# Graph networks on one core: the projections as chains, products of zeros ahead of them, and products over 128 lanes

## The chip, the core and the metric

The kernel runs on one core of a Trainium2 chip. The metric is device time of one execution in microseconds (us). PE is the engine of the matrix products, with PEld as its loading of weights; DVE and ACT are the vector and the activation engine, POOL issues the indirect DMAs, SP the plain ones.

## What is computed

3125 nodes with 64 features, 50000 edges. Four networks follow one another, each with a residual and a layernorm:

```python
x = _layernorm(x + tag(x, src, dst, edge_weight))      # three layers of two weighted hops
x = _layernorm(x + rgcn(edge_index, x, edge_type_8))   # two layers: h = einsum('nd,rdf->rnf', x, W);
                                                       # segment_sum(h[type, src], dst) + x @ root + bias
x = _layernorm(x + hyper(x, edge_index))               # two layers: x @ W, sum to edges, sum back, bias
x = _layernorm(x + mpnn(x, edge_attr_64, src, dst))    # two layers: relu(concat(h[src], e) @ W_msg + b),
                                                       # segment_sum to dst, relu(concat(h, agg) @ W_app + b) + h
```

## The kernel before, in words

The nodes are held as 25 blocks of 128 rows (`x`, `h64`, `agg`: 128 partitions, 25 x 64 or 25 x 128 values). Records of the edges are sorted by an indirect scatter (POOL, L621 and L642). From them a dense weighted adjacency matrix and two matrices of counts are made and kept in DRAM. Fourteen passes follow:

- Passes 0 to 5 multiply by the dense matrix (`dense_pass`, L797, and `turned_hop`, L821).
- Passes 6 and 7 gather one row of a table per edge (POOL, L663, a ring of four groups of eight tiles) and sum by destination (PE, L902). The counts are made beside them (L922, L924; ACT drains them, L1187 to L1191).
- Passes 8 to 11 multiply by the counts (`hyper_pass`, L873); ACT and DVE turn the counts into floats first (L1253, L1256, L1794); L885 turns the sums back.
- Passes 12 and 13 gather like 6 and 7, and project the edges' attributes beside it (L936, L946).

Between passes the features go through a small weight. There are eight such projections, in seven places: A rgcn1 (before pass 6), B rgcn2 (before 7), C hyper1 (before 8), D hyper2 (before 10), E mpnn1 (before 12), F app1 and mpnn2 (before 13), G app2 (after 13, before the last layernorm and the store of the result). Each goes over five groups of five blocks (NG = 5, GB = 5): five transposes into PSUM (L1004, L1027, L1061), a copy of the turned group to `xT` by ACT (L1216; in B by DVE, L1685 and L1686), five products with `xT`, which holds 64 lanes, as the loaded operand and the weight as the moving one (L1013 with 128 columns; L1040 and L1067 with 512, L1046 and L1071 for the root), and DVE's drain (`drain_products` L1631, `drain_relational` L1668, `drain_beside_counts` L1680). Each matrix product in float32 shows as two instructions in the profile.

`project` (L991) uses one PSUM place for turns and one for products, so that each group waits for the one before. `project_relational` (L1018) already turns group g + 1 before the products of g. A projection starts when the whole of its input is ready (`proj_in`, counted once for each).

What sets the order is written out by hand: each engine has its own list of steps, at L1079 to L1109 for PE, L1281 to L1299 for ACT, L1720 to L1854 for DVE, L566 to L599 for SP and L646 to L666 for POOL, tied by semaphores. SP stores the message table of passes 12 and 13 in one DMA once `table_made` is counted (L587, L588), then loads attributes; the result goes out in two DMAs (L597, L598). `layernorm` (L1644) is eight operations on DVE and one square root on ACT, over all 25 blocks.

## Time and profile before

| | |
|---|---|
| median of 3 runs | 4856.44 us (4855.47 to 4856.53) |
| the profiled execution | 4854.06 us, its span 4852.2 us |
| busy: PE, PEld, DVE, ACT, POOL | 77%, 61%, 30%, 23%, 50% |
| mean granted clock of PE | 0.669 |

The span runs from the first to the last instruction. The granted clock is a share of 2.4 GHz; two levels occur, 1.00 and 0.50. Times in the trace are us from the span's start.

### The profile page before, as it was taken

Reading aid. Unit: us, or ns where it says so; the run is one execution under the profiler, and the core shown is the slowest. Engines: PE = TensorE matmul, PEld = TensorE weight load, DVE = VectorE, ACT = ScalarE, POOL = GpSimd, SP = SyncE. Lnnn points to the kernel's source line nnn. Section 1 sums busy time; section 2 is a strip of 40 time slices with the busy share of each in tenths; the row PEclk is TensorE's granted clock in tenths of the full one; section 3 lists DMA queues with packets and bytes.
Section 4 is the critical chain, followed back from the end, with each engine's and each line's share of the span. In section 5 each row is a group of like instructions: output and inputs, shape, how many; then the busy total and the mean of one; then the engine's idle time right before and its main releaser. Section 6 shows DMA issues by size and latency. Waiting matters only on the chain.

```text
span 4852.2 us, 72971 instructions
## 1 busy us (share of the span) xinstructions
PE 3712.5 (77%) x19714; PEld 2940.2 (61%) x19715; DVE 1438.6 (30%) x4770; ACT 1110.2 (23%) x2169; POOL 2438.3 (50%) x2482
## 2 busy tenths in 40 slices
PE   5500088899999899777777557879997999889996
PEld 4500066688496599555554445654556888778885
DVE  8500088740000100444442433431233222122222
ACT  3200036500000000013452663007441111111111
POOL 0777788777000000177771756740004777557774
PEclk8555589999999899655555555558895555555555
DMA  3300025559878888312233332136562222222222
GB/s 139 72 2 2 2 84 196 171 181 295 278 243 266 317 288 284 116 40 61 70 81 84 91 83 61 26 54 224 194 226 44 52 52 52 32 53 52 52 52 30
DMA packets 439576, 570.54 MB, mean 118 GB/s; under 512 B 262443, under 2 KB 286652, under 8 KB 433820
## 3 DMA queue, kind: packets, MB, share of 16 engines
q1 hardware_dynamic: 358588, 472.40, 30.9%
q0 software_dynamic: 79712, 82.19, 9.2%
q10 hardware_dynamic: 1152, 14.48, 0.7%
q8 instruction: 55, 0.90, 0.1%
q14 instruction: 69, 0.57, 0.0%
HBM read 440.99 MB, written 127.84 MB: 117 GB/s over the span
## 4 chain that ended last, share of the span: by engine, by line
PE 37%; POOL 36%; issue 13%; ACT 5%; DMA 4%; DVE 4%; ACTq 1%; POOLq 0%; SPq 0%; DVEq 0%
POOL arena L663 29%; PE ps L797 11%; POOL records_p L621 8%; PE ps L873 6%; PE ps L759 6%; PE ps L821 5%; DMA arena<-adj 2%; PE ps L1013 2%; ACT arena L1187 1%; PE ps L922 1%; ACT ps L1191 1%; PE ps L1067 1%; PE ps L1040 1%; DVE arena L1354 1%; DMA arena<-table,arena 1%
## 5 line engine op out<-in xcount | busy, mean ns | idle before, releaser
L663 POOL DMA_INDIRECT arena<-table,arena x1664 | 1580.2, 950 | 1082.5 <-DMA table<-arena 532.1
L902 PE MATMUL ps<-arena 128*128 128x64 f32 x3328 | 790.2, 426 | 234.3 <-ACT arena L1234 111.5
L902 PEld LDWEIGHTS ps<-arena 128*128 128x128 f32 x3328 | 733.1, 329 | 317.9 <-issue 306.1
L759 PE MATMUL ps<-arena 128*128 128x256 f32 x1456 | 343.4, 393 | 465.7 <-DVE arena L1543 417.8
L759 PEld LDWEIGHTS ps<-arena 128*128 128x128 f32 x1456 | 279.4, 196 | 530.7 <-issue 493.1
L797 PE MATMUL ps<-arena 128*128 x5000 | 573.0, 278 | 22.2 <-DMA arena<-adj 22.1
L797 PEld LDWEIGHTS ps<-arena 128*128 128x128 f32 x5000 | 569.6, 194 | 26.5 <-DMA arena<-adj 16.0
L642 POOL DMA_INDIRECT records_d<-arena,slot_d x391 | 464.3, 1187 | 121.2 <-issue 118.0
L621 POOL DMA_INDIRECT records_p<-arena,slot_p x391 | 379.5, 971 | 233.2 <-issue 123.1
L652 POOL DMA_DIRECT2D table<-arena x10 | 5.5, 551 | 919.6 <-DVE arena L1673 832.7
L922 PE MATMUL ps<-arena 128*128 128x256 bf16 x728 | 285.3, 392 | 182.3 <-ACT ps L1191 106.3
L946 PE MATMUL ps<-arena 64*128 64x64 f32 x1664 | 382.0, 421 | 2.2 <-ACT arena L1226 2.2
L1578 DVE TENSOR_SCALAR arena<-iota_b,arena 128x128 bf16<-128x128 bf16 x728 | 193.7, 267 | 602.7 <-PE ps L924 602.6
L946 PEld LDWEIGHTS ps<-arena 64*128 64x128 f32 x1664 | 362.5, 327 | 15.1 <-ACT arena L1226 3.1
L1589 DVE TENSOR_SCALAR arena<-iota_f,arena 128x128 f32<-128x128 f32 x1664 | 350.5, 301 | 0.0
L1607 DVE TENSOR_TENSOR arena<-ps,arena 128x512 f32<-128x512 f32 x104 | 71.9, 691 | 827.4 <-DMA arena<-table,arena 827.4
L924 PE MATMUL ps<-arena 128*128 128x128 bf16 x1456 | 305.9, 313 | 0.0
L1187 ACT ACTIVATE arena<-ps 128x256 uint16<-128x256 f32 x325 | 124.8, 384 | 762.1 <-PE ps L924 749.9
L873 PE MATMUL ps<-arena 128*64 128x512 f32 (+1 forms) x1400 | 287.9, 559 | 1.0 <-DVE arena L1794 0.2
L821 PE MATMUL ps<-arena 128*64 128x512 f32 (+7 forms) x1000 | 276.3, 436 | 4.3 <-DMA arena<-adj 4.0
L922 PEld LDWEIGHTS ps<-arena 128*128 128x128 bf16 x728 | 75.8, 104 | 335.9 <-issue 335.9
L1234 ACT ACTIVATE arena<-arena 128x512 f32<-128x512 f32 x104 | 65.5, 630 | 892.1 <-DVE arena L1607 892.1
(273 smaller groups left out, 3703.9 us busy)
## 6 DMA issues: line engine op xcount, KB each, us to landing
arena<-adj SPq DMA_DIRECT2D x750, 320.0 KB, 3.5
adj<-arena SPq DMA_DIRECT2D x25, 1600.0 KB
arena<-cnt_s SPq DMA_DIRECT2D x50, 800.0 KB, 4.4
arena<-cnt_d SPq DMA_DIRECT2D x50, 800.0 KB, 4.4
arena<-table,arena POOLq DMA_INDIRECT x1664
arena<-records_d SPq DMA_DIRECT2D x104, 256.0 KB, 3.1
records_d<-arena SPq DMA_DIRECT2D x16, 884.0 KB, 13.1
arena<-records_d ACTq DMA_DIRECT2D x8, 1768.0 KB, 9.8
```

What stands on the lines that cost most here:

```text
L621: nc.gpsimd.indirect_dma_start(out=records_p, out_offset=bass.IndirectOffsetOnAxis(ap=slot_p[0:n, r:r + 1], axis=0), in_=recs[0:n, r, :], ...
L642: nc.gpsimd.indirect_dma_start(out=records_d, out_offset=bass.IndirectOffsetOnAxis(ap=slot_d[0:m, Q0[k] + j:Q0[k] + j + 1], axis=0), in_=r ...
L663: nc.gpsimd.indirect_dma_start(out=msg_ring[:, s, j * F:(j + 1) * F], out_offset=None, in_=tables[n], in_offset=bass.IndirectOffsetOnAxis( ...
L759: last = nc.tensor.matmul(ps[:, bass.ds(cols[j], SB)], to_f[s][:, j, :], from_f[s][:, j, :], start=False, stop=False, skip_group_check=True)
L797: last = nc.tensor.matmul(ps[:, c:c + P], adj_ring[:, j, k * P:(k + 1) * P], of[:, bass.ds(b, 1), :].rearrange("p a d -> p (a d)"), start= ...
L821: last = nc.tensor.matmul(ps[0:d, c0:c1], of[:, b, c:c + d], adj_ring[:, j, c0 - j * CHB * P:c1 - j * CHB * P], start=False, stop=False, s ...
L873: last = nc.tensor.matmul(ps[h * F:(h + 1) * F, q * BANK:q * BANK + c1 - c0], agg[:, b, 0:F], f_ring[:, r % FR, c0:c1], start=False, stop= ...
L902: last = nc.tensor.matmul(ps[:, bass.ds(c, d)], sel_ring[:, s, j, :], rhs, start=False, stop=False, skip_group_check=True)
L922: nc.tensor.matmul(ps[:, bass.ds(c, SB)], to, of, start=False, stop=False, skip_group_check=True)
L924: last = nc.tensor.matmul(ps[:, bass.ds(c + (SB + o * P), P)], of[:, o * P:(o + 1) * P], to, start=False, stop=False, skip_group_check=True)
L946: last = nc.tensor.matmul(ps[:, m0 + j * F:m0 + (j + 1) * F], attrT[:, j * P:(j + 1) * P], w_msge[l][:, :], start=True, stop=True, skip_gr ...
L1589: last = v.tensor_scalar(sel_ring[:, s, j, :], iota_f[:, 0:P], loc_dst[:, bass.ds(c0 + j, 1)], None, ALU.is_equal)
```

## The change

The weights of the projections get 128 rows in place of 64 and `xT` is used over 128 lanes; the upper 64 of both are cleared once. `keep_busy` issues products of zeros with zeros on PE (128 x 512, bf16) before A (40), C (40), D (16) and E (48). `project` becomes a chain: two places for turns and two for products (`turns_at`, `products_at`), group k + 1 turned ahead of the products of group k, app1 and mpnn2 in one chain of ten groups. `project_beside_counts` turns the next group between blocks 1 and 2. `proj_in` is counted per group, and the operation that makes the input (the layernorm's last, the relu, the copy of the sums) is cut into five. The additions of `x` and of hyper2's bias are moved to other places. The message table and the result are stored in five pieces. The diff, cut:

```diff
+CHAINED = {"hyper1": (4, 0), "hyper2": (0, 0), "mpnn1": (4, 0), "app1": (4, 0), "mpnn2": (4, NG), "app2": (4, 0)}
+
+READY = {name: k * NG for k, name in enumerate(n for n in PROJ if n != "mpnn2")}
...
+def turns_at(name, g):
+    base, pos = CHAINED[name]
+    return (base + 4 * ((pos + g) % 2)) % 8 * BANK
+
+
+def products_at(name, g):
+    return turns_at(name, g) + 2 * BANK
...
-        w_rel = [weight(F, F, TYPES) for k in range(2)]
-        w_root = [weight(F, ROOTW) for k in range(2)]
-        w_hyp = [weight(F, HID) for k in range(2)]
-        w_node = [weight(F, F, 2) for k in range(2)]
+        w_wide = [wo[0]]
+        w_rel = [weight(P, F, TYPES) for k in range(2)]
+        w_root = [weight(P, ROOTW) for k in range(2)]
+        w_hyp = [weight(P, HID) for k in range(2)]
+        w_node = [weight(P, F, 2) for k in range(2)]
+        w_appa = [weight(P, HID) for k in range(2)]
+        w_wide.append(wo[0])
         w_msge = [weight(F, F) for k in range(2)]
-        w_appa = [weight(F, HID) for k in range(2)]
...
@@ sync, gather passes @@
                 if PASSES[n].get("attr"):
-                    sp.wait_ge(table_made, g + 1)
-                    sp.dma_start(tables[n].rearrange("(p b) d -> p (b d)", p=P), t64.rearrange("p b d -> p (b d)"))\
-                        .then_inc(table_stored, 16)
+                    rows_out = tables[n].rearrange("(p b) d -> p b d", p=P)
+                    for k in range(NG):
+                        sp.wait_ge(product_out, PROJ["mpnn1" if g == 2 else "mpnn2"]["index"] * NG + k + 1)
+                        sp.dma_start(rows_out[:, k * GB:(k + 1) * GB, :], t64[:, k * GB:(k + 1) * GB, :])\
+                            .then_inc(table_stored, 16)
...
-            sp.wait_ge(table_made, len(GATHERS) + 1)
-            sp.dma_start(out[0:FULLB * P, :].rearrange("(b p) f -> p b f", p=P), x[:, 0:FULLB, :]).then_inc(out_stored, 16)
+            for k in range(NG):
+                sp.wait_ge(out_made, k + 1)
+                b0, b1 = k * GB, min((k + 1) * GB, FULLB)
+                sp.dma_start(out[b0 * P:b1 * P, :].rearrange("(b p) f -> p b f", p=P), x[:, b0:b1, :]).then_inc(out_stored, 16)
             sp.dma_start(out[FULLB * P:NODES, :], x[0:LASTN, FULLB, :]).then_inc(out_stored, 16)
-            sp.wait_ge(out_stored, 32)
+            sp.wait_ge(out_stored, 16 * (NG + 1))
 
 
@@ tensor @@
-            def project(name, inputs, weights):
...
+            def keep_busy(n, bank):
+
+                for _ in range(n):
+                    nc.tensor.matmul(ps[:, bank * BANK:(bank + 1) * BANK], zeros[:, 0:P], zeros[:, :], start=True,
+                                     stop=True, skip_group_check=True)
+
+            def project(chain, after_sums=False):
+
+                steps = [(name, of, w, g) for name, of, w in chain for g in range(NG)]
+                m0 = PROJ[chain[0][0]]["index"] * NG
+
+                def turn(k):
+                    name, of, _, g = steps[k]
+                    if name == "mpnn2":
+                        pe.wait_ge(product_out, m0 + g + 1)
+                    else:
+                        pe.wait_ge(proj_in, READY[name] + (NG if after_sums and g else g + 1))
+                    if k >= 2:
+                        pe.wait_ge(turned_sb, m0 + k - 1)
+                    c0 = turns_at(name, g)
                     for b in range(GB):
+                        last = nc.tensor.transpose(ps[0:F, c0 + b * P:c0 + (b + 1) * P], of[:, g * GB + b, 0:F], ident[:, :])
+                    last.then_inc(turned, 1)
+
+                turn(0)
+                for k, (name, _, w, g) in enumerate(steps):
+                    if k + 1 < len(steps):
+                        turn(k + 1)
+                    pe.wait_ge(turned_sb, m0 + k + 1)
+                    if k >= 2:
+                        pe.wait_ge(product_out, m0 + k - 1)
+                    c0 = products_at(name, g)
+                    for b in range(GB):
+                        last = nc.tensor.matmul(ps[:, c0 + b * HID:c0 + (b + 1) * HID], xT[:, k % 2, b * P:(b + 1) * P], w,
+                                                start=True, stop=True, skip_group_check=True)
@@ project_relational @@
+                    pe.wait_ge(proj_in, READY["rgcn1"] + g + 1)
...
-                        nc.tensor.matmul(ps[:, b * BANK:(b + 1) * BANK], xT[0:F, g % 2, b * P:(b + 1) * P],
+                        nc.tensor.matmul(ps[:, b * BANK:(b + 1) * BANK], xT[:, g % 2, b * P:(b + 1) * P],
...
@@ project_beside_counts @@
-                pe.wait_ge(proj_in, q["index"] + 1)
-                for g in range(NG):
-                    t = q["tr0"] + g
-                    pe.wait_ge(turned_sb, t)
-                    pe.wait_ge(product_out, q["index"] * NG + g)
+                m0 = q["index"] * NG
+
+                def turn(g):
+                    pe.wait_ge(proj_in, READY["rgcn2"] + g + 1)
+                    pe.wait_ge(product_out, m0 + max(g - 1, 0))
                     for b in range(GB):
                         c = 2 * BANK + b * P if b < 4 else 4 * BANK - P
                         last = nc.tensor.transpose(ps[0:F, c:c + P], of[:, g * GB + b, :], ident[:, :])
                     last.then_inc(turned, 1)
-                    pe.wait_ge(turned_sb, t + 1)
+
+                turn(0)
+                for g in range(NG):
+                    pe.wait_ge(turned_sb, m0 + g + 1)
                     for b in range(GB):
+                        if b == 2 and g + 1 < NG:
+                            turn(g + 1)
                         u = g * GB + b
                         pe.wait_ge(rel_out, NB + u - 1)
-                        nc.tensor.matmul(ps[:, u % 2 * BANK:(u % 2 + 1) * BANK], xT[0:F, g % 2, b * P:(b + 1) * P],
+                        nc.tensor.matmul(ps[:, u % 2 * BANK:(u % 2 + 1) * BANK], xT[:, g % 2, b * P:(b + 1) * P],
                                          flat(w_rel[1]), start=True, stop=True,
                                          skip_group_check=True).then_inc(rel_made, 1)
+                    if g + 1 < NG:
+                        pe.wait_ge(turned_sb, m0 + g + 2)
                     for b in range(GB):
                         last = nc.tensor.matmul(ps[:, 3 * BANK + b * F:3 * BANK + (b + 1) * F],
-                                                xT[0:F, g % 2, b * P:(b + 1) * P], w_root[1][:, 0:F],
+                                                xT[:, g % 2, b * P:(b + 1) * P], w_root[1][:, 0:F],
                                                 start=True, stop=True, skip_group_check=True)
                     last.then_inc(product, 1)
@@ order on tensor @@
+            keep_busy(40, 7)
-            project("hyper1", [x], [w_hyp[0][:, :]])
+            keep_busy(40, 7)
+            project([("hyper1", x, w_hyp[0][:, :])])
-            project("hyper2", [h64], [w_hyp[1][:, :]])
+            keep_busy(16, 2)
+            project([("hyper2", h64, w_hyp[1][:, :])])
-            project("mpnn1", [x], [flat(w_node[0])])
+            keep_busy(48, 2)
+            project([("mpnn1", x, flat(w_node[0]))])
-            project("app1", [agg], [w_appa[0][:, :]])
-            project("mpnn2", [h64], [flat(w_node[1])])
+            project([("app1", agg, w_appa[0][:, :]), ("mpnn2", h64, flat(w_node[1]))], after_sums=True)
-            project("app2", [agg], [w_appa[1][:, :]])
-
+            project([("app2", agg, w_appa[1][:, :])], after_sums=True)
@@ scalar, turn_out @@
+                    m = PROJ[name]["index"] * NG + g
+                    k = CHAINED[name][1] + g if name in CHAINED else g
+                    c0 = turns_at(name, g) if name in CHAINED else TR0
+                    act.wait_ge(turned, m + 1)
+                    if m > 1:
+                        act.wait_ge(product, m - min(k, 1))
+                    nc.scalar.copy(xT[0:F, k % 2, :], ps[0:F, c0:c0 + GB * P]).then_inc(turned_sb, 1)
@@ vector @@
+            v.memset(arena[F:P, w_wide[0]:w_wide[1]], 0.0)
...
             dve.wait_ge(meta_in, 16)
+            mark(v.memset(xT[F:P, :, :], 0.0))
             step(v.memset(zero_f[:, :], 0.0))
...
+            def groups():
+                return [slice(g * GB, (g + 1) * GB) for g in range(NG)]
@@ layernorm @@
-                step(v.tensor_tensor(x[:, :, :], z, wide_of(rstd[:, :]), ALU.mult))
+                for b in groups():
+                    v.tensor_tensor(x[:, b, :], z[:, b, :], rstd[:, b].unsqueeze(2).to_broadcast([P, GB, F]), ALU.mult)\
+                        .then_inc(done, 1)
@@ drain_beside_counts @@
+                def turned_here(g):
+                    dve.wait_ge(turned, q["tr0"] + g + 1)
+                    v.tensor_copy(xT[0:F, g % 2, 0:4 * P], ps[0:F, 2 * BANK:3 * BANK])
+                    v.tensor_copy(xT[0:F, g % 2, 4 * P:5 * P], ps[0:F, 4 * BANK - P:4 * BANK]).then_inc(turned_sb, 1)
+
                 for g in range(NG):
-                    dve.wait_ge(turned, q["tr0"] + g + 1)
-                    mark(v.tensor_copy(xT[0:F, g % 2, 0:4 * P], ps[0:F, 2 * BANK:3 * BANK]))
-                    step(v.tensor_copy(xT[0:F, g % 2, 4 * P:5 * P], ps[0:F, 4 * BANK - P:4 * BANK]))
-                    v.engine_nop().then_inc(turned_sb, 1)
+                    if g == 0:
+                        turned_here(0)
                     for b in range(GB):
+                        if b == 2 and g + 1 < NG:
+                            turned_here(g + 1)
                         u = g * GB + b
                         dve.wait_ge(rel_made, NB + u + 1)
@@ main order on vector @@
+            step(v.tensor_tensor(part[:, :, 0:F], part[:, :, 0:F], x[:, :, :], ALU.add))
@@ -1755,27 +1803,23 @@
-            step(v.tensor_tensor(h64[:, :, :], h64[:, :, :], x[:, :, :], ALU.add))
-            layernorm(h64[:, :, :], 1)
-            signal(proj_in)
-
+            layernorm(h64, 1, proj_in)
-            step(v.tensor_scalar(h64[:, :, :], h64[:, :, :], 0.0, None, ALU.max))
-            signal(proj_in)
+            for b in groups():
+                v.tensor_scalar(h64[:, b, :], h64[:, b, :], 0.0, None, ALU.max).then_inc(proj_in, 1)
+            dve.wait_ge(product_out, 2 * NG)
+            step(v.tensor_tensor(r64[:, :, :], r64[:, :, :], x[:, :, :], ALU.add))
-            step(v.tensor_tensor(h64[:, :, :], h64[:, :, :], x[:, :, :], ALU.add))
-            layernorm(h64[:, :, :], 2)
-            signal(proj_in)
-
+            layernorm(h64, 2, proj_in)
@@ -1811,25 +1855,30 @@
+                else:
+                    dve.wait_ge(proj_in, READY["hyper1"] + NG)
+                    step(v.tensor_tensor(x[:, :, :], x[:, :, :], b_hyp[1][:, :].unsqueeze(1).to_broadcast([P, NB, F]), ALU.add))
-                bias = b_hyp[k][:, :].unsqueeze(1).to_broadcast([P, NB, F])
-                step(v.tensor_tensor(h64[:, :, :], h64[:, :, :], bias, ALU.add))
-                    step(v.tensor_scalar(h64[:, :, :], h64[:, :, :], 0.0, None, ALU.max))
-                    signal(proj_in)
+                    step(v.tensor_tensor(h64[:, :, :], h64[:, :, :], b_hyp[0][:, :].unsqueeze(1).to_broadcast([P, NB, F]), ALU.add))
+                    for b in groups():
+                        v.tensor_scalar(h64[:, b, :], h64[:, b, :], 0.0, None, ALU.max).then_inc(proj_in, 1)
-            layernorm(h64[:, :, :], 3)
-            signal(proj_in)
-
+            layernorm(h64, 3, proj_in)
-            signal(table_made)
+
+            def sums_out(n, name):
+                for b in groups():
+                    v.tensor_copy(agg[:, b, 0:F], sums(n)[:, b, :]).then_inc(proj_in, 1)
+                dve.wait_ge(proj_in, READY[name] + NG)
+                signal(acc_saved)
@@ -1838,20 +1887,16 @@
-            v.tensor_copy(agg[:, :, 0:F], sums(12)).then_inc(acc_saved, 1)
-            signal(proj_in)
+            sums_out(12, "app1")
-            signal(proj_in)
-            signal(table_made)
+            dve.wait_ge(product_out, NG * 7)
+            step(v.tensor_tensor(h64[:, :, :], h64[:, :, :], x[:, :, :], ALU.add))
-            v.tensor_copy(agg[:, :, 0:F], sums(13)).then_inc(acc_saved, 1)
-            signal(proj_in)
+            sums_out(13, "app2")
-            step(v.tensor_tensor(h64[:, :, :], h64[:, :, :], x[:, :, :], ALU.add))
-            layernorm(h64[:, :, :], 4)
-            signal(table_made)
+            layernorm(h64, 4, out_made)
```

## Rows read from the trace of the kernel before

**Rows 1.** The page's chain that ended last, by engine.

```profile
PE 37%; POOL 36%; issue 13%; ACT 5%; DMA 4%; DVE 4%; ACTq 1%; POOLq 0%; SPq 0%; DVEq 0%
```

**Rows 2.** Groups of instructions by line and form: the gathers.

```profile
L663 POOL DMA_INDIRECT arena<-table,arena x1664 | 1580.2, 950 | 1082.5 <-DMA table<-arena 532.1 <-issue 501.6 <-PE ps L902 48.9
```

**Rows 3.** Windows: span; busy PE, PEld, DVE, ACT, POOL; PEclk; DMA share; GB/s.

```profile
1995.00:2043.00 48.00, 48.00 (x101) 25.23 (x101) 16.07 (x25) 2.06 (x3) 2.65 (x5) 0.50 0.27 110
1326.00:1339.00 13.00, 13.00 (x28) 3.84 (x26) 3.49 (x6) 4.14 (x7) 0.00 (x0) 1.00 0.17 49
1972.00:1973.00 1.00, 0.00 (x0) 0.00 (x0) 1.00 (x1) 0.00 (x0) 0.00 (x0) 0.88 0.00 0
1034.00:1035.00 1.00, 1.00 (x11) 1.00 (x10) 0.00 (x0) 0.00 (x0) 0.69 (x2) 0.96 0.00 0
3452.00:3454.00 2.00, 2.00 (x12) 2.00 (x11) 0.00 (x0) 0.00 (x0) 0.00 (x0) 0.50 0.00 0
3800.00:4000.00 200.00, 182.62 (x803) 164.69 (x802) 45.41 (x180) 30.50 (x40) 151.10 (x160) 0.50 0.27 53
```

**Rows 4.** Timeline of PE behind the first sums: start, length, what.

```profile
1029.63 3.15 PE L776 MATMUL ps<-zeros 128*128 128x512 bf16 x7 [9.73 <-DVEq L1560]
```

**Rows 5.** The chain in order of time, at seven places: start, length, what.

```profile
1352.58 139.58 PE ps L797 x1250
...
1670.93 2.51 PE ps L797 x10
...
1985.72 8.83 PE ps L1040 x10
...
1997.83 8.83 PE ps L1040 x10
...
2594.79 8.89 PE ps L1067 x10
...
2608.66 8.90 PE ps L1067 x10
...
3263.07 2.50 PE ps L1013 x10
```

**Rows 6.** Timeline at the first transposes of A, C, D, E and F.

```profile
1980.39 1.82 DVE L1654 TENSOR_TENSOR arena<-arena 128x1600 f32<-128x1600 f32 x1
...
1982.33 1.28 PE L1027 MATMUL ps<-ident,arena 128*64 128x128 f32 x5 [14.18 <-DVEq L1657]
...
3261.01 1.28 PE L1004 MATMUL ps<-ident,arena 128*64 128x128 f32 x5 [14.18 <-DVEq L1657]
...
3462.22 1.28 PE L1004 MATMUL ps<-ident,arena 128*64 128x128 f32 x5 [4.86 <-DVEq L1657]
...
3662.61 1.27 PE L1004 MATMUL ps<-ident,arena 128*64 128x128 f32 x5 [16.01 <-DVEq L1657]
...
4224.48 1.28 PE L1004 MATMUL ps<-ident,arena 128*64 128x128 f32 x5 [1.97 <-DVEq L1657]
```

**Rows 7.** Timeline behind C (two rows) and behind E (two rows).

```profile
3284.17 1.87 PE L776 MATMUL ps<-zeros 128*128 128x512 bf16 x4 [0.69 <-DVE arena L1699]
...
3291.21 1.59 ACT L1253 ACTIVATE arena<-arena 128x1664 f32<-128x1664 uint16 x1 [1.15 <-PE ps L873]
...
3686.06 0.32 SPq L588 DMA_DIRECT2D table<-arena  x1
...
3690.16 1.05 POOL L663 DMA_INDIRECT arena<-table,arena  x1 [457.17 <-DMA table<-arena]
```

**Rows 8.** Groups by line and form: two copies and a clearing.

```profile
L1216 ACT COPY arena<-ps 64x640 f32<-64x640 f32 x35 | 24.0, 687 | 172.1 <-PE ps L1004 132.8 <-PE ps L1027 39.3
...
L1673 DVE COPY arena<-ps 128x512 f32<-128x512 f32 x25 | 17.3, 691 | 35.3 <-PE ps L1040 35.3
...
L1558 DVE MEMSET arena<- 128x1600 f32 x1 | 1.4, 1392 | 10.2 <-issue 10.2
```

**Rows 9.** DMA issues: stores of the typed table, KB each, us to landing.

```profile
table<-arena POOLq DMA_DIRECT2D x10, 1280.0 KB, 4.7
```

More of the change, by code:

```diff
@@ L429, in gnn_kernel @@
         std_made = sem("std_made")
+        out_made = sem("out_made")
         out_stored = sem("out_stored")
@@ L989, in run_pass @@
                 close_pass()
-            def project(name, inputs, weights):
-                q = PROJ[name]
-                d = q["d"]
-                pitch = 256 if d == 3 * F else d
-                for g in range(NG):
-                    m = q["index"] * NG + g
-                    for k, (of, kd) in enumerate(zip(inputs, q["k"])):
-                        t = q["tr0"] + g * len(q["k"]) + k
-                        if g == 0 and k == 0:
-                            pe.wait_ge(proj_in, q["index"] + 1)
-                        if t:
-                            pe.wait_ge(turned_sb, t)
-                        for b in range(GB):
-                            last = nc.tensor.transpose(ps[0:kd, TR0 + b * P:TR0 + (b + 1) * P],
-                                                       of[:, g * GB + b, 0:kd], ident[:, :])
-                        last.then_inc(turned, 1)
-                    pe.wait_ge(turned_sb, q["tr0"] + (g + 1) * len(q["k"]))
-                    if m:
-                        pe.wait_ge(product_out, m)
-                    for b in range(GB):
-                        c0 = b * pitch
-                        for k, (wk, kd) in enumerate(zip(weights, q["k"])):
-                            last = nc.tensor.matmul(ps[:, c0:c0 + d], xT[0:kd, k, b * P:(b + 1) * P], wk,
-                                                    start=k == 0, stop=k + 1 == len(weights),
-                                                    skip_group_check=True)
@@ L1053, in project_beside_counts @@
                 q = PROJ["rgcn2"]
-                pe.wait_ge(proj_in, q["index"] + 1)
-                for g in range(NG):
-                    t = q["tr0"] + g
-                    pe.wait_ge(turned_sb, t)
-                    pe.wait_ge(product_out, q["index"] * NG + g)
+                m0 = q["index"] * NG
+                def turn(g):
+                    pe.wait_ge(proj_in, READY["rgcn2"] + g + 1)
+                    pe.wait_ge(product_out, m0 + max(g - 1, 0))
                     for b in range(GB):
@@ L1201, in turn_out @@
             def turn_out(name):
-                q = PROJ[name]
                 for g in range(NG):
-                    for k, kd in enumerate(q["k"]):
-                        t = q["tr0"] + g * len(q["k"]) + k
-                        m = q["index"] * NG + g
-                        act.wait_ge(turned, t + 1)
-                        to = k
-                        if q["d2"]:
-                            to = g % 2
-                            if m > 1:
-                                act.wait_ge(product, m - min(g, 1))
-                        elif m:
-                            act.wait_ge(product, m)
-                        nc.scalar.copy(xT[0:kd, to, :], ps[0:kd, TR0:TR0 + GB * P]).then_inc(turned_sb, 1)
+                    m = PROJ[name]["index"] * NG + g
[5 more added lines that the diff above has]
+                    nc.scalar.copy(xT[0:F, k % 2, :], ps[0:F, c0:c0 + GB * P]).then_inc(turned_sb, 1)
             def make_std(n):
@@ L1472, in _ @@
             for k in range(2):
[L1473 to L1475 removed]
+                v.memset(w_hyp[k][0:F, F:HID], 0.0)
+                v.memset(w_root[k][0:F, F:ROOTW], 0.0)
+                v.memset(w_appa[k][0:F, F:HID], 0.0)
+            v.memset(arena[F:P, w_wide[0]:w_wide[1]], 0.0)
             v.engine_nop().then_inc(pads_made, 1)
@@ L1631, in drain_products @@
             def drain_products(name, post):
-                q = PROJ[name]
-                d = q["d"]
-                pitch = 256 if d == 3 * F else d
                 for g in range(NG):
-                    dve.wait_ge(product, q["index"] * NG + g + 1)
+                    dve.wait_ge(product, PROJ[name]["index"] * NG + g + 1)
                     b = slice(g * GB, (g + 1) * GB)
-                    first = ps[:, 0:GB * pitch].rearrange("p (b d) -> p b d", d=pitch)[:, :, 0:d]
+                    c0 = products_at(name, g)
+                    first = ps[:, c0:c0 + GB * HID].rearrange("p (b d) -> p b d", d=HID)
                     post(b, first).then_inc(product_out, 1)
@@ L1642, in wide_of, with layernorm @@
                 return t.unsqueeze(2).to_broadcast([P, NB, n])
-            def layernorm(z, n):
+            def groups():
+                return [slice(g * GB, (g + 1) * GB) for g in range(NG)]
+            def layernorm(z, n, done):
                 step(v.tensor_reduce(mean[:, :], z, AX.X, ALU.add))
```

18 lines of the change are left out of this document (7 added, 11 removed).

## The prediction

> **What bounds the kernel now.** I read the chain of waits first: PE holds 37% of it, POOL 36% [rows 1]. POOL's part is issuing indirect DMAs: 1664 gathers of 950 ns, 0.30 us apart, so 8 tiles take 9.98 us, and PE held it back for 48.9 us in all four gather passes together [rows 2]. The change leaves those loops alone. What it touches is the seven places between passes where a matrix is turned and multiplied by a small weight: A (rgcn1), B (rgcn2), C (hyper1), D (hyper2), E (mpnn1), F (app1 and mpnn2), G (app2 and the store). Nothing else runs there, so each microsecond counts whole.
>
> Then the clock, stretch by stretch [rows 3]. In A, PE is busy without a gap for 48 us and the granted clock is 0.50 (1.2 GHz). Where whole-array products alternate with 64-lane ones it is 1.00 (2.4 GHz). A's products use 64 lanes. So to be busy is not enough. Products of zeros did count in one place: seven came first after an idle stretch at 1029.63, and the clock was at 0.96 by 1034 to 1035, 4.4 us after the first zero but 1.5 us after the first real product, which followed the seven zeros of 3.15 us [rows 3, 4]. Against that, products with only 64 moving columns let it fall: 0.50 with PE full at 3452 [rows 3].
>
> **Prices** [rows 5, 6]. At 2.4 GHz 1250 instructions of 128 columns took 139.58 us: 0.112 each, two to a product, 1.12 us for a group of five blocks. At 1.2 GHz the group is 2.2 (2.50 with its tail), and 128 lanes cost no more than 64: 2.50 and 2.51. Five transposes are 1.1 (1.28 with the tail), at full clock 0.55 (half, estimated). A 512-column product is 8.83 / 5 = 1.77 at half and about 0.88 at full clock. ACT's copy of a turned group is 0.69, DVE's copy of a block 0.69 [rows 8]: both below PE's terms, even at full clock. A product of zeros is 0.43 at half clock (3.15 us for seven with the tail), 0.215 at full [rows 4].
>
> **The chains, C as the pattern.** Before, turn, copy and products follow one another with one buffer: 3261.01 to 3284.17, 23.2 us for five groups [rows 6, 7]. Now group k+1 is turned before the products of k, into other banks. Full clock: 1.5 until the first products (0.55, tail, copy 0.69), then 5 x 1.12 + 3 x 0.55 = 7.25, a drain of 0.6: 9.4, saving 13.8. Half clock: 2.4 + 5 x 2.2 + 3 x 1.1 + 0.6 = 17.3, saving 5.9.
>
> **Place by place, at full clock.**
> A: the addition of x (1.82, a pass of the same size as the layernorm's last [rows 6]) leaves the path; it lands before the chunk copies, when DVE waits anyway. The layernorm's last step (1.82) is cut in five, so PE starts after the first fifth, about 0.5 (estimated, a fifth and a start-up): 1.3 earlier. Together 3.2. PE idled 14.18 us there [rows 6]; 40 products of zeros take 8.6 at full clock, hidden; at half they take 17.2 and would push the start back by 6. A group of 12.11 [rows 5] becomes 6.05: saves 29, less 1 if the clock falls in the 2.3 us between zeros and first transpose (it fell 4.7 us after PE stopped [rows 3]). The two turns in front save 1.3. Total -32. POOL's table stores, 4.7 us each [rows 9], fit in 6 apiece.
> B: a group takes 13.87 [rows 5]. New: 5 x 0.88 + 0.55 + 1.1, and about 0.3 of waiting for DVE's copy of the turned group (1.0, estimated from the 0.69 of a 512-column one) between blocks 1 and 2: 6.4. Four periods and a shorter last save 35; it begins at half clock, which gives back 2.5; the relu in pieces saves 0.75 (estimated, four fifths of a pass of 1.0). Total -33.
> C: start -3.1; the 40 zeros (10 at half clock, 4.3 us, then 6.5) end at 3257.7, where x is ready at 3257.9. Chain -13.8. Pass 8 is bound by ACT's conversions, which start after ACT's last copy; they come 15.7 earlier and lose the 1.15 they waited for PE [rows 7]. Total -16.9.
> D: the 16 zeros delay the start: PE was idle only 4.86 us [rows 6], they need about 5.7, so +0.9. Chain -13.8; zeroing and the cold first rows of pass 10 -2.2. Total -15.1.
> E: -3.2 as A (here it is hyper2's bias that is added elsewhere); chain -13.8; 48 zeros take 10.4 of 16.01 idle. The table goes out in five pieces: the one store landed 4.1 us after its issue [rows 7], the last fifth carries a fifth of the bytes: between 0 and 3 less, I take 1.4. The clock may fall in the gap (+1). Total -17.4. Its order on SP ahead of the attribute loads stays.
> F: no zeros. The copy of the sums in pieces starts PE 1.35 earlier. Ten groups in one chain: 1.5 + 11.2 + 8 x 0.55 + 0.9 = 18.0, plus 3.5 for a start at half clock and gaps; before, two chains of 23.5. Saves 25.5, store 1.4. Total -28.
> G: -1.35; 23.5 to 12.4 (half-clock start 2.5): -11.1; addition of x moved -1.85; out in pieces -1.1 (estimated between 0 and 2.5, as the last piece is a fifth). Total -15.4.
> Costs: clearing xT's upper half stands on the path into the first sums: 1.39 x 1280 / 1600 = +1.1 [rows 8]; bounds 0 (that stretch waits elsewhere later) and 1.1. Clearing the weights' upper half hides behind POOL's scatter, which runs long after; uncovered it would cost 1.7. The additions of x before passes 7 and 13 (1.8 each) delay DVE's selections; the first sums wait 10 us for gathers, so nothing; uncovered 3.7.
> Sum: -32 - 33 - 16.9 - 15.1 - 17.4 - 28 - 15.4 + 1.1 = **-156.7 us**. The profiled execution took 4854.06 (span 4852.2), 2.4 under the median; that gives 4697.4, or 4699.7 from the median. I say 4700.
>
> The unknown is whether the padded products raise the clock. Bounds: not at all (below) and at once. I take nearly at once, since whole-array products ran at 1.00 in the dense passes, and zeros as data counted.
>
> **Rivals.**
> Transposes: no row shows transposes on their own holding the clock. They are a third of PE's time in C to G, under a tenth in A and B. If they let it fall, A and B keep -65, C, D and E save what half clock does plus 2 each (in A it fell 4.7 us after the work stopped): -11, -7, -12.5; F -15.7, G -10.2; with +1.1 -120, **4736**. For it: PE at 91% with transposes and 64-wide products stayed at 0.50 [rows 3]; against: that stretch has both other causes. The Trainium skill, "TensorE: Matmul & The Clock Gate", Part 4, says that transpose mode does not count as PE being busy in the same way. By that rule the time would be this rival's, 4736; no trace here has shown it alone.
> Lanes of zeros do not count, or the cause in A was another. Then all stays at half clock: A -3.2, B -9 (period 11.8), C -9, D -5, E -10.5, F -15.7, G -10.2, +1.1: -61.5, **4795**. Against: zeros as data counted once [rows 3, 4].
> Slower: passes 12 and 13. PE is busy 91% there at 0.50 [rows 3], so a group takes it 9.1 of POOL's 9.98 us. If more time at full clock is paid back by a grant below 0.50, PE becomes the bound in 104 groups. From 9.98 + 156.7 / 104 = 11.5 us a group the whole is slower; at 12.0 it is +210 - 157 = +53, **4910**. No row shows a clock below 0.50.
>
> **Chances.** Forecast 0.58, transposes 0.22, half clock 0.15, slower 0.02, 0.03 for something between. About 0.2% (10 us) can be told from no change. Faster 0.97, same 0.01, slower 0.02. The range: 4686 (all gaps smaller, no warm-up) to 4748 (the transposes rival and its bounds); the half-clock case stays outside.
>
> **What would show it.** Clock 1.00 in A and B, groups of 6.05 and 6.4; C's chain 9.4 long, with clock 1.00; D's first transpose about 1 us later after pass 9; passes 12 and 13 still 9.98 a group at 0.50. Wrong if A's products stay at 1.77 (lanes), if C to G fall to 0.50 while A holds (transposes), or if the gather passes stretch.

## The result, and the profile after

The kernel before ran at 4855.95 us and the changed one at **4691.24 us** (medians of four runs each; 4684.74, 4684.89, 4697.59 and 4700.14 for the changed one). The ratio is 0.9662, 95% interval 0.9641 to 0.9683. The profiled execution took 4684.74 us, with a span of 4682.9 and a mean granted clock of 0.693 (0.669 before). Its span is 169.3 us shorter.

The chain that ended last, by engine, now has POOL ahead of PE [rows 1]:

```profile
POOL 38%; PE 36%; issue 14%; ACT 5%; DVE 4%; DMA 3%; ACTq 1%; POOLq 0%; DVEq 0%; SPq 0%
```

Groups by line and form: the gathers cost what they did, and stood 83 us less waiting for the tables' DMAs, behind which the work between the passes lies [rows 2]:

```profile
L687 POOL DMA_INDIRECT arena<-table,arena x1664 | 1581.4, 950 | 998.5 <-issue 501.5 <-DMA table<-arena 449.2 <-PE ps L926 47.8
```

Windows (columns as in [rows 3]): A's first group (three rows), the rest of A, then from B, C, D, E and F, and the stretch of pass 12 shown before. The last two rows are the starts of B and F.

```profile
1970.00:1972.00 2.00, 0.94 (x5) 0.49 (x5) 1.99 (x5) 0.46 (x1) 0.00 (x0) 0.74 0.00 0
1972.00:1976.00 4.00, 3.63 (x9) 1.97 (x10) 0.76 (x2) 0.91 (x2) 0.00 (x0) 0.50 0.00 0
1976.00:1978.00 2.00, 2.00 (x4) 0.89 (x3) 0.74 (x2) 0.00 (x0) 0.00 (x0) 0.56 0.04 8
1978.00:2004.00 26.00, 26.00 (x109) 15.32 (x108) 17.86 (x27) 2.06 (x3) 2.23 (x4) 1.00 0.49 202
2562.00:2588.00 26.00, 26.00 (x102) 13.69 (x101) 19.18 (x33) 0.00 (x0) 2.22 (x4) 1.00 0.49 202
3183.00:3193.00 10.00, 9.63 (x73) 7.60 (x71) 5.64 (x11) 3.09 (x6) 0.00 (x0) 1.00 0.51 210
3366.00:3374.00 8.00, 7.77 (x71) 7.50 (x69) 2.44 (x7) 4.13 (x6) 0.00 (x0) 1.00 0.00 0
3555.00:3562.00 7.00, 7.00 (x63) 7.00 (x64) 3.33 (x8) 2.52 (x4) 0.00 (x0) 1.00 0.20 73
4105.00:4118.00 13.00, 13.00 (x120) 13.00 (x119) 7.11 (x16) 5.22 (x8) 0.00 (x0) 1.00 0.10 38
3800.00:4000.00 200.00, 182.39 (x802) 163.94 (x802) 45.75 (x180) 30.51 (x40) 151.23 (x161) 0.50 0.27 53
...
2554.00:2560.00 6.00, 5.03 (x12) 2.20 (x10) 2.33 (x5) 0.00 (x0) 0.00 (x0) 0.50 0.00 0
4099.00:4104.00 5.00, 4.69 (x22) 3.89 (x23) 1.50 (x5) 1.37 (x2) 0.00 (x0) 0.50 0.00 0
```

A had been 48 us of busy PE at 0.50. It and every chain now run at 1.00 (2.4 GHz) once they are under way; at 0.50 are still A's first group, the first 8 us of B, and the first 5 to 6 us of F and of G, which have no zeros ahead of them. Pass 12 is unchanged, PE still 91% busy at 0.50.

PE's timeline (start, length, what) at C: the zeros, then a chain with turn and product alternating, with a wait of 0.23 us ahead of the first products only.

```profile
3175.29 10.55 PE L1018 MATMUL ps<-zeros 128*128 128x512 bf16 x39 [0.24 <-issue]
3185.98 1.28 PE L1036 MATMUL ps<-ident,arena 128*64 128x128 f32 x10
3187.49 1.38 PE L1048 MATMUL ps<-arena 128*128 128x128 f32 x10 [0.23 <-ACT arena L1252]
3188.71 0.71 PE L1036 MATMUL ps<-ident,arena 128*64 128x128 f32 x5
3189.25 1.28 PE L1048 MATMUL ps<-arena 128*128 128x128 f32 x10
...
3195.87 0.81 PE L800 MATMUL ps<-zeros 128*128 128x512 bf16 x3 [0.90 <-DVE arena L1746]
```

### The profile page after: what moved, and what is told of

Read it like the earlier page. It is cut to its first block, busy times and chain, and to the rows that moved or that the text cites. A ratio compares the mean times of both kernels' runs of the same rounds, so it can differ in the third digit from the quotient of the medians.

```text
span 4682.9 us, 73280 instructions
## 1 busy us (share of the span) xinstructions
PE 3617.4 (77%) x19841; PEld 2882.2 (62%) x19859; DVE 1445.3 (31%) x4804; ACT 1109.8 (24%) x2169; POOL 2439.7 (52%) x2482
## 4 chain that ended last, share of the span: by engine, by line
POOL 38%; PE 36%; issue 14%; ACT 5%; DVE 4%; DMA 3%; ACTq 1%; POOLq 0%; DVEq 0%; SPq 0%
POOL arena L687 30%; PE ps L821 12%; POOL records_p L645 8%; PE ps L897 6%; PE ps L783 6%; PE ps L845 5%; DMA arena<-adj 1%; ACT arena L1230 1%; PE ps L946 1%; ACT ps L1234 1%; DVE arena L1390 1%; DMA arena<-table,arena 1%; ACT arena L1211 1%; PE ps L1048 1%; ACT arena L1232 1%
```

## The experiments

The kernels ran in sets of three or four, each set on one chip with the kernel before beside them. This table, worked out from the timelines, has for each profiled execution the time from the end of the pass ahead to the next pass's first zeroing product (for G to the end of the span). "Lanes" is the 128-lane products, "zeros" the products of zeros, "chains" all the rest of the change.

```
us                 A     B     C     D     E     F     G    median of runs
before           76.1  72.4  37.3  28.0  39.5  49.0  44.1   4855 to 4859
zeros            76.1  72.3  37.3  25.8  39.5  49.0  44.1   4848.4
lanes            48.7  52.7  31.0  21.5  34.8  36.5  37.5   4769.3
chains           73.2  65.1  29.8  23.0  32.0  38.5  35.4   4801.4
chains, zeros    72.7  65.1  21.8  15.7  24.0  38.5  35.3   4757.9
chains, lanes    45.8  37.4  22.5  15.0  25.1  21.1  28.5   4700.3
changed kernel   45.5  38.9  20.8  14.0  23.0  21.5  28.6   4691.2
  profiled again 42.4  38.0  20.6  14.7  22.7  21.3  28.8   4697.0
64 lanes, no gap 43.9  65.1  21.8  15.0  23.9  38.5  35.3   4742.0
zeros, 64 lanes  44.1  38.6  28.7  18.1  24.6  20.5  28.0   4706.3
transposes       42.6  38.4  20.8  15.3  24.5  20.6  28.0   4693.4
more zeros       42.6  38.8  20.8  14.0  24.6  20.8  28.0   4680.5
and more         42.4  38.6  20.6  13.8  22.8  20.9  26.6   4677.1
```

**Lanes back to 64.** In all five places such as

```
-  nc.tensor.matmul(ps[:, b * BANK:(b + 1) * BANK], xT[:, g % 2, b * P:(b + 1) * P], flat(w_rel[0]), ...
+  nc.tensor.matmul(ps[:, b * BANK:(b + 1) * BANK], xT[0:F, g % 2, b * P:(b + 1) * P], flat(w_rel[0])[0:F], ...
```

> The changed kernel with its chains and its zeros, but the projections' products over 64 lanes again. Theory (64-lane products leave the granted clock at 0.50 however busy PE is, 128-lane ones raise it): A and B go back to a period of about 12 us a group (5.93 and 6.15 in the changed kernel, five groups each, some +30 us each), the chains of C to G run at 3.3 us a group instead of 1.66 (+8 each in C, D, E and G, +14 in F): 4795 us, clock 0.50 in A and B. Rival (it is PE's unbroken work that raises the clock, not the lanes): 4685 to 4700 us as the changed kernel, clock 1.00 in B.

Measured 4757.9 us, but as two pairs: 4740.62 and 4741.91, 4773.89 and 4777.25. In the profiled run (4773.89) B and F were as the theory has them, at 0.50 with PE wholly busy. C, D and E were not: there the 64-lane chain stayed at 1.00 behind the zeros, and C took 21.8 us, 1 more than in the changed kernel, not 8. Windows of this kernel in A (two), C and F:

```profile
1975.00:1978.00 3.00, 0.83 (x6) 0.59 (x7) 2.54 (x7) 0.91 (x2) 0.00 (x0) 0.83 0.00 0
...
1985.00:2030.00 45.00, 45.00 (x94) 23.57 (x93) 14.81 (x24) 2.06 (x3) 2.23 (x4) 0.50 0.28 117
3246.00:3254.00 8.00, 7.74 (x62) 6.59 (x60) 2.19 (x5) 4.02 (x6) 0.00 (x0) 1.00 0.01 2
4170.00:4190.00 20.00, 20.00 (x84) 15.99 (x83) 5.41 (x12) 4.12 (x6) 0.00 (x0) 0.50 0.02 9
```

So 64-lane products do not raise the clock, yet may keep a high one; neither the 4795 of the theory nor the 4685 to 4700 of the rival came. The two pairs suggested that A keeps it in some runs.

**The same without the gap ahead of A.**

```
-            keep_busy(40, 7)
+            keep_busy(52, 7)
             project_relational(x)
```

> The kernel with 64-lane products, chains and zeros, and 52 zeros instead of 40 ahead of A, so that A's first transposes come without a gap at granted clock 1.00. Its predecessor ran at 4741 to 4742 in two runs and at 4774 to 4777 in two; the profiled one was of the second kind, and its clock fell to 0.50 at some 1977 us, after a gap. Theory (64-lane products do not raise the clock but hold it when they find it high and no gap comes): A takes 46 to 48 us at 1.00 in every run, all near 4741. Rival (64-lane products let it fall after a while whatever is ahead): A about 70 us, 4775.

Measured 4742.04 us (4737.93 to 4749.41, no run near 4774). A took 43.9 us, a little less than the 46 to 48 expected; the first window is A's, the two others are B's and F's in the same kernel, and PE's timeline is that of A's start:

```profile
1980.00:2004.00 24.00, 24.00 (x96) 13.44 (x96) 15.67 (x25) 2.06 (x3) 2.23 (x4) 1.00 0.53 218
2562.00:2590.00 28.00, 28.00 (x55) 13.18 (x54) 11.04 (x18) 0.00 (x0) 1.16 (x2) 0.50 0.23 94
...
4135.00:4155.00 20.00, 20.00 (x85) 16.15 (x85) 4.82 (x10) 3.54 (x6) 0.00 (x0) 0.50 0.02 8
```

```profile
1972.91 0.71 PE L1062 MATMUL ps<-ident,arena 128*64 128x128 f32 x5
...
1975.12 4.55 PE L1074 MATMUL ps<-arena 64*128 64x512 f32 x10
```

The same 64-lane products ran at 1.00 for a whole stretch when they found it high and came without a gap, and at 0.50 for a whole stretch when they found it low. This theory held. That the two slower runs of its predecessor were those in which the clock fell in A fits the 34 us between the pairs and the 28.8 us that A saves here (72.7 to 43.9), but it is not shown: the faster ones were not profiled.

**Without zeros.**

```
-                for _ in range(n):
+                for _ in range(0):
```

> The changed kernel without the products of zeros. Theory (the zeros only bring the clock up ahead of A, C and E, and the 128-lane products raise it anyway after some 5 us): +2 in A, +3 each in C and E, 0 to +3 in D, together +8 to +11 us over the changed kernel, 4693 to 4710; the clock is at 0.50 when the first group of A and of C begins and at 1.00 by the second or third. Rival 1 (the zeros do nothing): no difference. Rival 2 (without them the clock never comes up in C, D and E, whose work is 9.4 us long): +25, about 4715.

Measured 4700.34 us (4689.4 to 4701.85), 9.1 above the changed kernel's first runs and 3.3 above its second ones, each from another set: the zeros are worth little beside the lanes. The runs of the two kernels overlap, so the totals don't tell them apart; the places do, for one profile each. C costs 1.7, D 0.9 and E 2.1 more. A costs the same in the profiles where its first group is at half clock either way. Rival 2 fell: the clock came up within the chains (C's first ten products took 2.42 us, the next ten 1.28).

**Lanes alone, in the kernel before.** Only its weights and turned inputs get 64 more lanes of zeros:

```
-        w_rel = [weight(F, F, TYPES) for k in range(2)]
+        w_rel = [weight(P, F, TYPES) for k in range(2)]
...
+            v.memset(arena[F:P, w_wide[0]:w_wide[1]], 0.0)
...
+            mark(v.memset(xT[F:P, :, :], 0.0))
...
-                            last = nc.tensor.matmul(ps[:, c0:c0 + d], xT[0:kd, k, b * P:(b + 1) * P], wk,
+                            last = nc.tensor.matmul(ps[:, c0:c0 + d], xT[:, k, b * P:(b + 1) * P], wk,
```

> The kernel before with nothing but the 128-lane products (weights and turned inputs with 64 lanes of zeros): no chains, no zeros, no earlier starts. Theory (lanes alone raise the clock where PE has few gaps): A falls from 12.1 us a group to about 6.3 and B from 13.9 to about 8, together -55 us; in C to G, where PE waits for each copy, the clock stays at 0.50 and nothing is won: 4800 us. If it rises there too, each of the 30 groups is 1.6 us shorter: 4755. Rival (lanes do not matter): 4856.

Measured 4769.27 us (ratio 0.9831, 0.9815 to 0.9848): 86 of the change's 165 us, between the 4800 expected and the 4755 for a clock that rises everywhere. The expectation that C to G stay at 0.50 was wrong. PE's timeline at C, groups 1 and 2 of five, with a wait of 0.78 us before each group's products:

```profile
3210.21 2.50 PE L1015 MATMUL ps<-arena 128*128 128x128 f32 x10 [0.78 <-ACT arena L1218]
3212.51 1.27 PE L1006 MATMUL ps<-ident,arena 128*64 128x128 f32 x5
3214.56 1.38 PE L1015 MATMUL ps<-arena 128*128 128x128 f32 x10 [0.77 <-ACT arena L1218]
```

The products fall from 2.50 to 1.38 between them: 128 lanes raised the clock in spite of the waits.

**Chains alone** (both of the edits above in the changed kernel: 64 lanes, no zeros).

> The changed kernel over 64 lanes and without zeros: the chains, the pieces of the layernorms and the table stores in pieces alone. Theory: as the kernel with 64 lanes and zeros, plus a few us, since A, C and E begin at half clock: 4795 to 4805, 50 to 60 us under the kernel before; clock 0.50 in every one of the seven places. Rival (unbroken work raises the clock by itself): under 4720.

Measured 4801.38 us (4797.96 to 4803.44), inside the 4795 to 4805. PE was busy for 50 of 50 us at 0.50 in A and in B, and the chains of C to G stood at 0.50 too.

```profile
1980.00:2030.00 50.00, 50.00 (x99) 25.17 (x98) 17.08 (x26) 2.06 (x3) 2.23 (x4) 0.50 0.25 105
2590.00:2640.00 50.00, 50.00 (x99) 24.11 (x98) 19.49 (x33) 0.00 (x0) 2.22 (x4) 0.50 0.25 105
```

**Zeros alone, in the kernel before** (the four calls of `keep_busy` ahead of A, C, D and E).

> The kernel before with nothing but the products of zeros ahead of A, C, D and E: no chains, 64-lane products. Theory (64-lane products hold a high clock for some us, also with gaps): the five groups of C, D and E each 1.5 us shorter, -7 each, -21 together, 4835; where A's gap leaves the clock at 1.00, 25 us more in that run, 4810. Rival (with PE waiting for every copy the clock falls at once): 4856.

Measured 4848.35 us (ratio 0.9985, 0.9975 to 0.9994). Near the rival: A, C and E gained nothing at all. PE's timeline at C (two rows) and at D (three):

```profile
3244.07 10.18 PE L994 MATMUL ps<-zeros 128*128 128x512 bf16 x40
3258.39 1.27 PE L1010 MATMUL ps<-ident,arena 128*64 128x128 f32 x5 [4.14 <-DVEq L1667]
...
3452.73 1.38 PE L1019 MATMUL ps<-arena 64*128 64x128 f32 x10 [0.77 <-ACT arena L1226]
3454.04 0.74 PE L1010 MATMUL ps<-ident,arena 128*64 128x128 f32 x5
3455.55 2.50 PE L1019 MATMUL ps<-arena 64*128 64x128 f32 x10 [0.78 <-ACT arena L1226]
```

Here `x` is still added on this path and the layernorm isn't cut in pieces, so the zeros ended 4.14 us before C's input and the clock was gone. At D it was still up, but it fell after the first of the serial 64-lane groups (1.38, then 2.50). D kept 2.2 us of that. Of the rest of the profile's 8.8 us, 4 lie in passes 8 to 11 and 2.9 ahead of A, where the two kernels are the same.

**Zeros over 64 lanes.**

```
-  nc.tensor.matmul(ps[:, bank * BANK:(bank + 1) * BANK], zeros[:, 0:P], zeros[:, :], ...
+  nc.tensor.matmul(ps[:, bank * BANK:(bank + 1) * BANK], zeros[0:F, 0:P], zeros[0:F, :], ...
```

> The changed kernel with the products of zeros over 64 lanes instead of 128 (same columns, same time each). Theory (64 lanes do not raise the clock): C, D and E as without zeros: 22.5, 15.0 and 25.1 us from the end of the pass ahead; ahead of A they may hold what they find. Total 4690 to 4710. Rival (any product raises it): 20.8, 14.0, 23.0 as in the changed kernel.

Measured 4706.31 us (4699.6 to 4717.5). The clock did what the theory says, but the cost in C was more than I expected, 28.7 us: at 0.50 forty zeros last 17.25 us, longer than the wait they fill, and the chain starts late; D, at 18.1 instead of 15.0, likewise. In E, where they found the clock high, 48 of them held it.

```profile
3179.48 17.25 PE L1018 MATMUL ps<-zeros 64*128 64x512 bf16 x40
...
3562.20 10.53 PE L1018 MATMUL ps<-zeros 64*128 64x512 bf16 x48
```

**Transposes in the zeros' place.**

```
-                for _ in range(n):
-                    nc.tensor.matmul(ps[:, bank * BANK:(bank + 1) * BANK], zeros[:, 0:P], zeros[:, :], ...
+                for _ in range(2 * n):
+                    nc.tensor.transpose(ps[:, bank * BANK:bank * BANK + P], zero_f[:, 0:P], ident[:, :])
```

> The changed kernel with its products of zeros replaced by twice as many transposes of a 128 x 128 tile of float32 zeros (the same time by the rows: 0.11 us each at full clock). Theory (a transpose over 128 lanes holds and raises the clock like a product): the chains of C and E begin at 1.00, C takes 20.8 us and E 23.0 from the end of the pass ahead, total as the changed kernel. Rival (transposes do not raise the clock, as the Trainium skill, TensorE: Matmul & The Clock Gate, Part 4, has it): C 22.5 and E 25.1 as in the kernel without zeros, A's zeros end at 0.50, total +5 to +10.

Measured 4693.44 us (4691.68 to 4699.41). C took 20.83 us, as in the changed kernel; nothing but transposes ran on PE in these three windows, and the clock rose (with nothing in this wait, in the kernel without zeros, it was still 0.50 at C's first products):

```profile
3175.00:3178.00 3.00, 3.00 (x15) 3.00 (x15) 2.93 (x2) 0.00 (x0) 0.00 (x0) 0.50 0.36 86
3178.00:3180.00 2.00, 2.00 (x17) 2.00 (x16) 1.93 (x3) 0.00 (x0) 0.00 (x0) 0.79 0.27 54
3180.00:3186.00 6.00, 5.81 (x54) 5.57 (x53) 5.57 (x7) 0.22 (x1) 0.00 (x0) 1.00 1.01 406
```

The Trainium skill, "TensorE: Matmul & The Clock Gate", Part 4, says that transpose mode does not count as PE being busy in the same way. This measurement speaks against it, for float32 transposes over 128 lanes at least (the profile lists them as MATMUL, one instruction each where a float32 product has two). E took 24.5 us, near its slower case, for another reason: its transposes began at full clock and ended 2.27 us before its input, and E's first ten products then took 2.50 us.

**The changed kernel once more.**

> The changed kernel itself once more, beside the two others of this set. Its first four runs came in two pairs, 4685 and 4698 to 4700 us. Theory (its clock depends on where in time its short lulls fall: the gap ahead of A, the lulls ahead of the turn-backs, the starts of passes 9 and 11): again a spread of 10 us or more, median 4685 to 4700, and a profile that differs from the first in the granted clock of A's first groups or of passes 8 to 11. Rival (the spread comes from the stretch before A, where the two kernels are the same): the end of pass 5 alone moves, 1960 to 1967.

Measured 4697.03 us (4689.31, 4693.18, 4697.03, 4701.11, 4701.15; ratio 0.9672, 0.9659 to 0.9685). The two profiles of one program differ in both of the ways named. Pass 5 ended at 1959.63 in the first and at 1962.26 in the second. And PE's timeline has, for A's first group in the first profile, and in the second profile A's first group, then the turn-back that ends pass 9, D's zeros and D's first transposes:

```profile
1973.41 6.63 PE L1074 MATMUL ps<-arena 128*128 128x512 f32 x10
```

```profile
1975.34 4.46 PE L1074 MATMUL ps<-arena 128*128 128x512 f32 x10
...
3356.43 8.99 PE L909 MATMUL ps<-ident,arena 128*128 128x64 f32 x50 [1.10 <-ACT arena L1294]
3365.22 5.41 PE L1018 MATMUL ps<-zeros 128*128 128x512 bf16 x16
3370.46 1.26 PE L1036 MATMUL ps<-ident,arena 128*64 128x128 f32 x10
```

The same gap of 2.28 us ahead of A cost the clock in one and not in the other; the turn-back took 5.79 in the first profile and 8.99 in the second. So the short lulls are a gamble, and the theory held in that; what decides when the clock falls is not shown. The rival's part is real too, but smaller: 2.6 of the 8.4 us between the two profiles.

**More zeros.** 50 instead of 40 ahead of A, and in the hypergraph passes:

```
+                keep_busy(4, 7)
                 for h in range(2):
                     pe.wait_ge(accT_out[h], k + 1)
...
             hyper_pass(8)
+            keep_busy(10, 2)
             hyper_pass(9)
...
             hyper_pass(10)
+            keep_busy(10, 2)
             hyper_pass(11)
```

> The changed kernel with more zeros: 50 instead of 40 ahead of A, so that PE has no gap of 2.28 us before A's first transposes; 4 in the lull of 1.1 us ahead of each turn-back of the hypergraph passes; 10 in the lull of 2.4 us between passes 8 and 9 and between 10 and 11. Theory (the clock falls after a lull, and zeros in it hold it): A's first group at 1.00, -3 us; all four turn-backs 5.8 us (one of them took 8.8), -3; passes 9 and 11 begin at 1.00, -1.5 each; together -6 to -9 against the changed kernel. Rival (the fall comes at some moments whether or not there is a lull): no difference in A and in the turn-backs, and up to +1.

Measured **4680.5 us** (4679.31 to 4681.72; ratio 0.9636, 0.9620 to 0.9652). A took 42.6 us at 1.00 from its first product, and all four turn-backs 5.79. From the end of pass 5 to the end of the span the profile is 6.2 us shorter than the changed kernel's first and 12.0 shorter than its second, where 6 to 9 were expected. The four runs lie within 2.4 us. E lost 1.6 again: its 48 zeros began at full clock and ended 2.40 us before E's input, and the clock fell as E's first products began. A's first products, the turn-back that ends pass 9 and E's first products:

```profile
1975.04 4.46 PE L1075 MATMUL ps<-arena 128*128 128x512 f32 x10
...
3356.03 5.79 PE L910 MATMUL ps<-ident,arena 128*128 128x64 f32 x50 [0.22 <-ACT arena L1297]
...
3550.14 2.44 PE L1049 MATMUL ps<-arena 128*128 128x128 f32 x10 [0.23 <-ACT arena L1255]
```

**And more.** 56 zeros ahead of E, and in passes 12 and 13:

```
                             if more:
                                 turn_attr(l, ni, ns)
+                            else:
+                                keep_busy(16, 4)
                             sum_group(n, i, s)
```

> The kernel with more zeros, and two additions: 56 instead of 48 ahead of E, where they now begin at full clock and ended 2.4 us before E's input; and 16 in the lull of 5.76 us ahead of the last group's sums in passes 12 and 13. Theory: E -1.6 us (its chain at 1.00 throughout); in each of passes 12 and 13 the last sums at 1.00 (3.67 to 1.85) and F and G from the start at 1.00 (-2.5 each), -4 each; together -9, 4671 us. Rival (zeros from 0.50 take 5 to 6 us to raise the clock and the lull is too short): F and G as before, the last sums up to 1.5 us later each, 4679 to 4682.

Measured **4677.08 us** (4675.63 to 4682.71; ratio 0.9633, 0.9620 to 0.9646), not the 4671 of the theory, a little under the 4679 to 4682 of the rival, and each run faster than each of the five of the changed kernel beside it (4689.31 at least). The kernel with more zeros ran on another chip, and the totals of the two overlap; from the end of pass 5 on, this profile is 6.9 us shorter than that one's. E took 22.8, as expected. The lull's zeros raised the clock, and the last sums fell from 3.67 to 2.63 us; but it fell again by F's second five transposes, behind waits of 0.6 and 0.9 us, and F kept its 20.9 us; G gained 1.4. PE's timeline there and two windows (the second is F's first groups):

```profile
4086.51 5.41 PE L1021 MATMUL ps<-zeros 128*128 128x512 bf16 x16
4092.41 2.63 PE L927 MATMUL ps<-arena 128*128 128x64 f32 x16 [0.50 <-ACT arena L1275]
...
4095.66 0.74 PE L1039 MATMUL ps<-ident,arena 128*64 128x128 f32 x5 [0.61 <-DVE arena L1884]
4097.25 1.27 PE L1039 MATMUL ps<-ident,arena 128*64 128x128 f32 x5 [0.86 <-DVE arena L1884]
```

```profile
4091.00:4094.00 3.00, 2.50 (x16) 1.71 (x13) 0.52 (x1) 0.63 (x1) 0.00 (x0) 1.00 0.00 0
...
4097.00:4100.00 3.00, 2.75 (x13) 2.61 (x14) 0.19 (x1) 0.80 (x2) 0.00 (x0) 0.50 0.00 0
```

## Why the prediction was right, and where it was not

Predicted were 4700 us, in a range of 4686 to 4748; measured were 4691.24, then 4697.03. The forecast's central step is that the padded products raise the clock in all seven places and the chains close the gaps. It is what the runs show: A, B, F and G come up within their own products, C, D and E behind the zeros and, in the kernel without them, within their products too. Lanes alone and chains alone put prices on both: 86 and 54 us, and 155 together. That is 15 more than their sum, 8 of it in B, where the chains saved 7.3 us with 64-lane products and 15.3 with 128-lane ones.

By place, from the pass's end to the next gather (A, B, E, F), to the zeroing product (C, D) or to the end (G): A -29.8 us (predicted -32), B -32.7 (-33), C -16.5 (-16.9), D -14.0 (-15.1), E -18.8 (-17.4), F -29.9 (-28), G -15.5 (-15.4). Together -157.2 against -157.8. That is nearer than the steps deserve, and luck in part, since misses went both ways:

- **A, "less 1 if the clock falls in the 2.3 us"**: it fell in the first profile and cost 3.1 us (45.5 against 42.4 in the second, 42.6 with the gap closed). The term was mis-sized, three times too small. The 4.7 us from PE's stop to the fall, read from the kernel before, was no guide either: here the clock fell 2.7 us after the last zero. A's later groups took 5.93 us instead of 6.05.
- **C**: the chain took 9.9 us instead of 9.4.
- **D, "the 16 zeros delay the start", +0.9**: wrong in the first profile. There the turn-back left the clock at 1.00, the zeros took 3.40 us instead of 5.7, and D's first transposes came 4.15 us after pass 9, 0.7 earlier than before (4.86 [rows 6]). In the second the turn-back fell to half clock, the zeros took 5.41, and D's start was 0.2 later. I had taken as fixed a clock that varies.
- **E, "the clock may fall in the gap (+1)"**: the zeros began at half clock, lasted 12.10 us instead of 10.4 and left a gap of 0.44; nothing fell. The table's last piece brought the first gather 1.77 us behind the zeroing product instead of 4.09 [rows 7], 2.3 gained where I took 1.4. F's store likewise: 1.75 instead of 4.16.
- **B**: period 6.15 instead of 6.4, and the rest as said.
- **Passes 8 to 11** were given no change but D's 2.2. With their gaps they took 3.7 us less in the first profile and 4.8 more in the second: the turn-backs at 5.8 or near 9 us, and the passes' first rows at either clock. This I had left out, and the zeros of the later experiments fix it.
- **"Products with only 64 moving columns let it fall"** [rows 3]: the row at 3452 is the turn-back that ends pass 9. The same fifty products stayed at 1.00 in each of the eight cases with four zeros in the lull ahead of them, and came out either way with the lull open; so these products did not bring the clock down by themselves.
- **xT's clearing, +1.1**, can't be told from the scatter: the first zeroing product stood at 1029.63 before and between 1029.69 and 1034.18 in the eleven profiles with it, a spread of 4.5.

Of the 169.3 us, 8.5 stand ahead of A (pass 5 ended at 1959.63 instead of 1968.15), where the forecast had nothing but the +1.1 for the clearing. For the forecast that part is luck. Over the eleven profiles of the experiments that point lies between 1960.85 and 1966.99, 1960.85 in the kernel before with lanes alone and 1965.26 in the one with zeros alone. Why this stretch of dense passes varies stays open. Without it the first profile would be at 4693. From the end of pass 5 on, the first profile is 160.8 us shorter than the one before and the second 155.0, on either side of the forecast.

Of the rivals, **transposes** fell twice: the chains, a third of them transposes, stayed at 1.00, and transposes alone raised the clock. **Lanes of zeros do not count** fell in every kernel with them. Its price, 4795, was wrong as well: I had the chains of C, D and E at half clock if lanes do not help, but the kernel with zeros and 64 lanes ran at 4742 to 4758, since 64-lane work keeps what the zeros raised. The step behind it, that products over 64 lanes are what puts the clock at 0.50, was too simple. The 4795 is near what lanes and zeros both missing give, 4801. **Slower, through passes 12 and 13**: those passes took 532.9 and 532.7 us from first gather to end, 532.4 both before; full clock elsewhere was paid back nowhere.

## What to carry to other kernels

Where a profile shows PE wholly busy at granted clock 0.50, look at how many lanes its products use before shortening anything: filling the upper half with zeros cost nothing per product here and was worth 86 us in a kernel otherwise untouched, more than the whole reordering (54). Products of zeros are worth their place only where they leave no gap up to the work they warm for and where, at half clock, they don't outlast the wait; a gap of about 2 us kept the clock in one run and lost it in the next, so a count that closes it may also narrow the spread of the runs (15 and 12 us in the changed kernel's two sets, 2.4 and 7 in the two kernels with more zeros, with only four or five runs in each). Where a clock may stand at either level when a step begins, cost the step at both.

## What was unexpected of the hardware

- What 64-lane products do to the clock depends on where they find it: they left it at 0.50 through 50 us of unbroken work, and at 1.00 through 24 us of the same instructions. 128-lane ones raised it with waits of 0.78 us between them.
- All-zero operands raised it as real data did, and so did transposes of zeros.
- The fifty products that turn the sums back at the end of passes 8 to 11 (128x64, behind a lull of 1.1 us) took 5.79 us in some executions and 8.45 to 9.81 in others; with four zeros in the lull they took 5.79 in all eight that were profiled.
